# Cross-attention in a fused decoder layer: value products in two blocks of six slots, and output projection of merged units

**Profiler page.** The page is one execution under the profiler, slowest core; times in us unless marked ns, Lnnn a source line. Parts: engine busy times, 40 slices in busy tenths (PEclk is TensorE's granted clock), DMA queues, the critical chain, the costliest instruction groups (busy, mean ns, idle before and its releaser), DMA issues. The chain is left out here.

```text
span 1098.0 us, 28115 instructions
## 1 busy us (share of the span) xinstructions
PE 933.6 (85%) x9336; PEld 768.3 (70%) x9336; DVE 800.9 (73%) x1526; ACT 578.1 (53%) x1188; POOL 599.3 (55%) x665
## 2 busy tenths in 40 slices
PE   3588888888663899999999999999884799999996
PEld 2577777778552677777777777777663588888886
DVE  3588888888747776677767777767663878888885
ACT  1566665755321566776666767666663223333332
POOL 4767668766657655556555566655301544333343
PEclk9699999999985999999999999999997799999998
DMA  4110101100134776676766676666521100000001
GB/s 130 34 27 18 34 17 33 33 17 17 35 86 121 174 178 151 170 177 154 177 161 157 164 178 164 162 164 168 140 49 54 47 5 22 22 21 20 19 19 34
DMA packets 84132, 97.54 MB, mean 89 GB/s; under 512 B 33074, under 2 KB 77172, under 8 KB 80884
## 3 DMA queue, kind: packets, MB, share of 16 engines
q1 hardware_dynamic: 84068, 96.73, 34.8%
HBM read 68.67 MB, written 27.87 MB: 88 GB/s over the span
## 5 line engine op out<-in xcount | busy, mean ns | idle before, releaser
L1122 ACT ACTIVATE PT<-bank 128x448 f32<-128x448 f32 x384 | 206.8, 550 | 142.1 <-PE bank L1006 138.8
L1088 DVE TENSOR_REDUCE nm<-bank 112x1 bf16<-112x375 f32 (+1 forms) x352 | 246.8, 723 | 33.4 <-PE bank L993 32.1
L993 PE MATMUL bank<-KS,QS 126*112 126x375 bf16 x512 | 148.2, 343 | 18.8 <-DVE nm L1088 11.0
L1006 PE MATMUL bank<-QS,KS 127*128 127x112 bf16 x1536 | 139.2, 213 | 7.0 <-DMA QS<-mT 4.5
L1518 POOL TENSOR_TENSOR hT<-h,hT 128x448 fp32r<-128x448 f32 x64 | 79.2, 1271 | 103.7 <-DVE hT L123 103.7
L123 POOL CAST kp<-kf 128x375 bf16<-128x375 f32 x64 | 45.7, 715 | 153.5 <-ACT kf L1157 139.4
L1006 PEld LDWEIGHTS bank<-QS,KS 127*128 127x128 bf16 x1536 | 98.1, 98 | 42.2 <-ACT PT L1122 8.4
L130 PEld LDWEIGHTS bank<-w,hT 128*112 128x112 f32 x768 | 92.0, 175 | 12.5 <-issue 6.0
L130 PE MATMUL bank<-w,hT 128*112 128x256 f32 x768 | 96.8, 281 | 3.3 <-POOL hT L1518 3.1
L971 PE MATMUL bank<-PT,V 128*17 128x112 f32 x3072 | 98.7, 261 | 0.3 <-ACT aT L1127 0.2
L130 PE MATMUL bank<-xp,w 128*128 128x448 f32 x384 | 92.3, 376 | 1.0 <-DVE w L1444 1.0
(11 more groups left out here) (180 smaller groups left out, 2084.2 us busy)
## 6 DMA issues: line engine op xcount, KB each, us to landing
k_parts<-kp SPq DMA_DIRECT2D x32, 562.5 KB, 4.9
KS<-k_parts SPq DMA_DIRECT2D x32, 562.5 KB, 5.4
KS<-k_parts SPq DMA_DIRECT2D x32, 375.0 KB, 6.1
ctxr<-in_ctxT SPq DMA_DIRECT2D x32, 187.5 KB, 4.5
KS<-k_parts SPq DMA_DIRECT2D x32, 187.5 KB, 6.2
q_parts<-qp SPq DMA_DIRECT2D x16, 336.0 KB, 3.6
QS<-q_parts SPq DMA_DIRECT2D x32, 168.0 KB, 5.7
xT<-in_xT SPq DMA_DIRECT2D x16, 224.0 KB, 2.9
```

What stands on the lines that cost most here:

```text
L993: mm = pe.matmul(mx_bank[bank_of(g, h - first)][0:S, 0:SC], QS[kk][jj][0:SHIFT_ROW, h, :], KS[kk][jj][0:SHIFT_ROW, h, :], start=True, stop ...
L1006: mm = pe.matmul(st_bank[slot % 2][:, i * S:(i + 1) * S], KS[k][j][:, u * 4 + i, CHUNK[c]:CHUNK[c] + 128], QS[k][j][:, u * 4 + i, :], star ...
L1088: dve.tensor_reduce(nm[:, first:first + n], src, AX.X, ALU.max, negate=True).then_inc(s["max_done"], 1)
L1122: act.activation(PT[(j * SLOTS + slot) % RING][:, :], st_bank[slot % 2][:, 0:W], ACT.Exp).then_inc(s["pt_done"], 1)
```

**Starting point.**

| what | value |
|---|---|
| median of 3 runs | 1101.99 us (1101.46 to 1105.13) |
| the profiled execution: its own time, its span | 1099.81 us, 1098.0 us |
| PE busy in the whole span | 933.6 us (85%) |
| DVE busy in the whole span | 800.9 us (73%) |
| between 480 and 560 us (attention): PE, DVE, ACT busy | 77.11, 58.08, 55.73 us |
| between 400 and 800 us: PE before a row-score product, waiting for DVE's maxima (L993 for L1088) | 7.1 us, 27 times |
| output projection (L1041) of two consecutive batches starts at | 508.09 and 522.92 us |

**Task.**

```python
# x (32, 112, 256), ctx (32, 375, 128), 16 heads of 16 dims
qh = (q @ Wq + bq).reshape(B, LQ, HEADS, D_K).transpose(0, 2, 1, 3)
kh = (k @ Wk + bk).reshape(B, LKV, HEADS, D_K).transpose(0, 2, 1, 3)
vh = (v @ Wv + bv).reshape(B, LKV, HEADS, D_K).transpose(0, 2, 1, 3)
scores = jnp.einsum('bhqd,bhkd->bhqk', qh, kh) * scale
attn = jax.nn.softmax(scores, axis=-1)
out = jnp.einsum('bhqk,bhkd->bhqd', attn, vh)
concat = out.transpose(0, 2, 1, 3).reshape(B, LQ, D_MODEL)
return concat @ Wo + bo
...
x = _layernorm(x + _L0_xattn_ref(x, ctx_512, ctx_512, ...), axis=-1)
```

**Patch.** The value products go in two blocks of six slots (at slot 7 and at slot 1 of the next batch) and the ring PT has eight buffers. Units 1 and 3 now write their four heads with 32 columns, laid out so that the wanted 16 dims end at partitions 16 to 31 of each group of 32 and the denominator at partition 15. VectorE then spreads the denominators of even and odd units with two shuffles of half the width, joins both, and joins the sums, with two predicated copies; Ln, Exp and the multiplication work on half the width, and the projection takes two products instead of four. TensorE also issues 48 semaphore increments at the start of the stage. The diff, cut to its core:

```diff
+    upper = np.repeat((row[:, None] % 32 >= DK).astype(np.int32), 2 * S, axis=1)
...
-        ... ("V0", [128, 2, CHUNKS, NH, VW], F32)])
+        ... ("V0", [128, 2, CHUNKS, NH * VW + 1], F32)])
...
+def dims_of(v):
+    return v[:, 1:NH * VW + 1].rearrange("p (h d) -> p h d", h=NH)[:, :, 0:DK]
+
+def weighed(v, h):
+    first, last = (h * VW + 1, (h + 1) * VW + 1) if h // 4 % 2 == 0 else ((h + 1) * VW - 2 * DK, (h + 1) * VW)
+    return v[:, first:last]
...
+LEAD = 48
...
-    wo = sb("wo", [128, UNITS, E])
+    wo = sb("wo", [128, UNITS // 2, E])
+    upper = sb("upper", [128, 2, S], I32)
...
-    RING = 6
+    RING = 8
+    BLOCK = SLOTS // 2
...
+    by_unit = aT[:, :].rearrange("p (w r s) -> p w r s", w=2, r=2)
...
             pe.wait_ge(s["w_here"], NW)
+            for _ in range(LEAD):
+                apart(pe, m)
...
-                    mm = pe.matmul(pv_bank[32 * i:32 * i + VW, u * S:(u + 1) * S], V[k][:, j, c, u * 4 + i, :], PT[...][...],
+                    v = weighed(V[k][:, j, c, :], u * 4 + i)
+                    mm = pe.matmul(pv_bank[32 * i:32 * i + v.shape[1], u * S:(u + 1) * S], v, PT[...][...],
...
                         if slot == 1 and there(b - 1, B):
-                            for c in range(CHUNKS):
-                                weigh(b - 1, k if j else nk, 1 - j, SLOTS - CHUNKS + c)
-                        elif slot % CHUNKS == 1 and slot > 1 and there(b, B):
-                            for c in range(CHUNKS):
-                                weigh(b, k, j, slot - 1 - CHUNKS + c)
+                            for n in range(BLOCK):
+                                weigh(b - 1, k if j else nk, 1 - j, BLOCK + n)
+                        if slot == 1 + BLOCK and there(b, B):
+                            for n in range(BLOCK):
+                                weigh(b, k, j, n)
...
-                                for u in range(UNITS):
-                                    mm = pe.matmul(misc[0:S, 0:E], aN[:, u * S:(u + 1) * S], wo[:, u, :], start=(u == 0), stop=(u == UNITS - 1))
+                                for w in range(2):
+                                    mm = pe.matmul(misc[0:S, 0:E], aN[:, w, :], wo[:, w, :], start=(w == 0), stop=(w == 1))
...
                         if there(b - 1, B) and slot == 3:
...
-                            dve.stream_shuffle(zb[:, :], aT[:, :], [DK] * 32).then_inc(s["zb_done"], 1)
+                            for r in range(2):
+                                dve.stream_shuffle(zb[r][:, :, :], by_unit[:, :, r, :], [DK - r] * 32).then_inc(s["zb_done"], 1)
+                            dve.wait_ge(s["zb_done"], b * 4 - 2)
+                            apart(dve, m)
+                            dve.copy_predicated(zb[0][:, :, :], upper[:, :, :], zb[1][:, :, :]).then_inc(s["zb_done"], 1)
+                            dve.copy_predicated(by_unit[:, :, 0, :], upper[:, :, :], by_unit[:, :, 1, :]).then_inc(s["zb_done"], 1)
                         if there(b - 1, B) and slot == 6:
...
-                            dve.tensor_tensor(aN[:, :], aT[:, :], rz[:, :], ALU.mult).then_inc(s["aN_done"], 1)
+                            dve.wait_ge(s["zb_done"], b * 4)
+                            dve.tensor_tensor(aN[:, :, :], by_unit[:, :, 0, :], rz[:, :, :], ALU.mult).then_inc(s["aN_done"], 1)
...
-                                act.activation(lz[:, :], zb[:, :], ACT.Ln).then_inc(s["lz_done"], 1)
+                                act.activation(lz[:, :, :], zb[0][:, :, :], ACT.Ln).then_inc(s["lz_done"], 1)
...
-                                act.activation(rz[:, :], lz[:, :], ACT.Exp, scale=-1.0).then_inc(s["rz_done"], 1)
+                                act.activation(rz[:, :, :], lz[:, :, :], ACT.Exp, scale=-1.0).then_inc(s["rz_done"], 1)
...
-    wo = np.zeros((4, 32, UNITS, E), np.float32)
-    wo[:, 0:DK] = a["L0_xattn_Wo"].reshape(UNITS, 4, DK, E).transpose(1, 2, 0, 3)
+    wo = a["L0_xattn_Wo"].reshape(UNITS // 2, 2, 4, DK, E).transpose(2, 1, 3, 0, 4)
```

More of the change, by code:

```diff
@@ L68, in constants @@
     own_batch = (batch_of[:, None] == np.arange(FT)[None, :] // S).astype(f)
+    upper = np.repeat((row[:, None] % 32 >= DK).astype(np.int32), 2 * S, axis=1)
     own_rows = np.repeat((row[:, None] % LR == np.arange(LR)[None, :]).astype(f)[:, :, None], E // LR, axis=2)
-    return {"c_own_batch": own_batch, "c_own_rows": own_rows, "c_vmask": vmask, "c_ident": ident, "c_masks": np.ascontiguousarray(masks), "c_keep": keep.reshape(128, SEG * S)}
+    return {"c_upper": upper.reshape(128, 2, S), "c_own_batch": own_batch, "c_own_rows": own_rows, "c_vmask": vmask, "c_ident": ident, "c_masks": np.ascontiguousarray(masks), "c_keep": keep.reshape(128, SEG * S)}
 def after(eng, sem, value):
@@ L172, in shared_tiles @@
         + [(f"xp{k}{i}", [128, KE, GT], F32R) for k in range(2) for i in range(2)],
-        [("KS00", [SHIFT_ROW + 1, NH, SC], BF16), ("QS00", [SHIFT_ROW + 1, NH, S], BF16), ("V0", [128, 2, CHUNKS, NH, VW], F32)])
+        [("KS00", [SHIFT_ROW + 1, NH, SC], BF16), ("QS00", [SHIFT_ROW + 1, NH, S], BF16), ("V0", [128, 2, CHUNKS, NH * VW + 1], F32)])
     m.gla = {**g1, **g2}
@@ L297, in values @@
         act.wait_ge(s["v_ps"], i + 1)
-        act.activation(t["V0"][:, 0, i, :, 0:DK], out[:, 0:E].rearrange("p (h d) -> p h d", h=NH), ACT.Identity, scale=t["vmask"][:, i:i + 1]).then_inc(s["v_sb"], 1)
+        act.activation(dims_of(t["V0"][:, 0, i, :]), out[:, 0:E].rearrange("p (h d) -> p h d", h=NH), ACT.Identity, scale=t["vmask"][:, i:i + 1]).then_inc(s["v_sb"], 1)
     if g == 15:
@@ L799, in attention_phase @@
     QS = [[sb(f"QS{k}{j}", [SHIFT_ROW + 1, NH, S], BF16) if k or j else m.att["QS00"] for j in range(2)] for k in range(2)]
-    V = [m.att["V0"], sb("V1", [128, 2, CHUNKS, NH, VW])]
-    RING = 6
+    V = [m.att["V0"], sb("V1", [128, 2, CHUNKS, NH * VW + 1])]
+    RING = 8
+    BLOCK = SLOTS // 2
     HEADS = [(0, 2), (2, 1), (3, 2), (5, 1), (6, 2), (8, 1), (9, 2), (11, 1), (12, 2), (14, 1), (15, 1)]
@@ L809, in attention_phase @@
     aT = sb("aT", [128, W])
[L810 to L813, removed]
+    zb = [sb(f"zb{i}", [128, 2, S]) for i in range(2)]
+    lz = sb("lz", [128, 2, S])
+    rz = sb("rz", [128, 2, S])
+    aN = sb("aN", [128, 2, S])
+    by_unit = aT[:, :].rearrange("p (w r s) -> p w r s", w=2, r=2)
     r2 = sb("r2", [S, E])
@@ L830, in attention_phase @@
     N = PAIRS
-    NW = 7 * 16
+    NW = 8 * 16
     def pieces(p, j):
@@ L864, in _ @@
             sp.dma_start(wo[:, :, :], io["Wo_units"]).then_inc(s["w_here"], 16)
+            sp.dma_start(upper[:, :, :], io["c_upper"]).then_inc(s["w_here"], 16)
             sp.wait_ge(s["ones_done"], 2)
@@ L970, in weigh @@
                 for i in range(4):
-                    mm = pe.matmul(pv_bank[32 * i:32 * i + VW, u * S:(u + 1) * S], V[k][:, j, c, u * 4 + i, :], PT[(j * SLOTS + slot) % RING][:, i * S:(i + 1) * S],
+                    v = weighed(V[k][:, j, c, :], u * 4 + i)
+                    mm = pe.matmul(pv_bank[32 * i:32 * i + v.shape[1], u * S:(u + 1) * S], v, PT[(j * SLOTS + slot) % RING][:, i * S:(i + 1) * S],
                                    start=(c == 0), stop=(c == CHUNKS - 1), skip_group_check=True)
@@ L1054, in _ @@
                     for c in range(CHUNKS):
-                        dve.tensor_copy(V[k][:, j, c, :, DK:DK + 1], vmask[:, c:c + 1].to_broadcast([128, NH, 1]))
+                        dve.tensor_copy(V[k][:, j, c, 0:NH * VW + 1:VW], vmask[:, c:c + 1].to_broadcast([128, NH + 1]))
             def step(p, half, k):
@@ L1128, in step @@
                             if slot == 4:
-                                act.wait_ge(s["zb_done"], b)
-                                act.activation(lz[:, :], zb[:, :], ACT.Ln).then_inc(s["lz_done"], 1)
+                                act.wait_ge(s["zb_done"], b * 4 - 1)
+                                act.activation(lz[:, :, :], zb[0][:, :, :], ACT.Ln).then_inc(s["lz_done"], 1)
                             if slot == 5:
@@ L1162, in step @@
                                 after(act, s["pv_ps"], (q - 3) * SLOTS)
-                                act.activation(V[nk if j == 0 else k][:, 1 - j, i, :, 0:DK], pj[:, 0:E].rearrange("p (h d) -> p h d", h=NH), ACT.Identity, scale=vmask[:, i:i + 1]).then_inc(s["v_sb"], 1)
+                                act.activation(dims_of(V[nk if j == 0 else k][:, 1 - j, i, :]), pj[:, 0:E].rearrange("p (h d) -> p h d", h=NH), ACT.Identity, scale=vmask[:, i:i + 1]).then_inc(s["v_sb"], 1)
             steps(act, -1, 2, N - 4, N + 1, step)
@@ L1626, in laid_out @@
         "ctxT": a["ctx_512"].reshape(B * SC, C).T, "Wk": a["L0_xattn_Wk"][:, by_dim], "Wv": a["L0_xattn_Wv"], "Wq": a["L0_xattn_Wq"][:, by_dim],
-        "Wo_units": wo.reshape(128, UNITS, E), "bk": a["L0_xattn_bk"][by_dim].reshape(KE, 128).T, "bq": a["L0_xattn_bq"][by_dim].reshape(KE, 128).T,
+        "Wo_units": wo.reshape(128, UNITS // 2, E), "bk": a["L0_xattn_bk"][by_dim].reshape(KE, 128).T, "bq": a["L0_xattn_bq"][by_dim].reshape(KE, 128).T,
     })
```

**Estimate beforehand.** VectorE's row maxima were taken to bound slot 9 to slot 5, TensorE alone slot 5 to slot 9. Terms summed to +0.4 to +0.6 us a batch, +12 to +18 us over about 30; lower end taken: 1114 us, range 1088 to 1128.

**Effect.** The kernel now needs 9.4% more time.

The changed kernel takes 1205.85 us in the median (1204.62 to 1211.31), the kernel before 1103.13 us beside it: 1.094 times as long (95% interval 1.090 to 1.098), or 102.7 us more. Its profiled execution has a span of 1204.3 us against 1098.0 us.

The account below looks back on a forecast made before the run.

Parts of the forecast that it names:

- The longer block at slot 1 delays the maximum of group 6 by 0.55 us: Slot 1: the block takes 0.56 us longer, so group 6's maximum, which had waited 0.15 us, starts 0.55 us later.
- VectorE's chain behind it grows by 0.75 us: Behind group 6's maximum: two shuffles and two copies, 1.4 us for 0.66 us; last group's scores start 1.3 us later.
- From group 10 to slot 9, minus 0.95 us for the projection and plus 0.56 us for the longer block: Last group's scores to slot 9: halved projection and longer block leave about 0.9 us of the 1.3 us delay.
- At slots 9 to 11 TensorE keeps 0.3 us of the block that is gone: Slots 9 to 11: the missing block gives TensorE 0.70 us, but waits for maxima leave perhaps 0.3 us.
- The narrower multiplication saves 0.3 us only behind the last maximum: VectorE's multiplication on half the width: saves 0.3 us, but only behind the last maximum.
- The sum: Whole batch: +0.4 to +0.6 us, over about 30 batches +12 to +18 us, of which the lower end was taken.
- The way to the other side, 1081 us: Attention stage: waits absorb VectorE's extra work, TensorE keeps about 0.7 us a batch, 1081 us; chance of faster 0.25.

**Why the prediction was wrong.**

The main cause of the 102.7 us is that VectorE's new work stands in front of row maxima for which TensorE waits: the merge of the units put 1.7 us more of it there, and TensorE, idle for 2.35 us of 4, then ran at half its clock in most batches. The longer blocks of value products are a second, smaller cause; they delay the same maxima further. With the merge alone (blocks of three slots, ring of six) the kernel took 1151.4 us, with the longer blocks alone 1134.3 us, against 1103 us before. With one of the two predicated copies moved behind the maxima and nothing else altered, the time of the changed kernel fell from 1205.9 to 1159.1 us; with the merge alone and that copy moved it took 1096.1 us. The two causes do not simply add: alone they cost 47.8 and 30.8 us, 78.6 us together, 24 us less than both at once. The 48 semaphore increments are not the cause, since the kernel of 1096.1 us has them too.

The row scores are made in 11 groups (0 to 10), and VectorE takes the maximum of each; groups 6 to 10 come between slot 1 and slot 5, groups 0 to 2 from slot 9 on. "Filled" is the changed kernel with products that nobody reads put into the waits before groups 9 and 10, so that TensorE keeps working there.

The prediction was 1114 us in a range of 1088 to 1128 us. The direction was right, the size was not. Point by point, each for one batch of 14.87 us:

- **The longer block at slot 1 delays the maximum of group 6 by 0.55 us.** Right. The change of the block size alone made the stretch from slot 1 to the scores of group 10 0.55 us longer (6.08 against 5.53 us).
- **VectorE's chain behind it grows by 0.75 us.** Mis-sized; this is the first failed term. The scores of group 10 came 2.24 us later, so the chain grew by 1.69 us: from the start of the first shuffle to the start of the next maximum it took 2.15 us where it had taken 0.55 us, and most of the rest is the subtraction behind it (0.62 against 0.55 us). The prediction took 1.4 us for the four half-width instructions, 0.35 us each, and set against them 0.66 us, the duration of the old shuffle, though the next maximum had started 0.55 us after it. From start to start two of the four did take 0.31 and 0.33 us; but the first copy starts 0.15 us after the end of the second shuffle, and the second copy took 1.05 instead of 0.40 us. It took 0.40 us only when GpSimd was idle: moved behind the maxima it always took 0.40 to 0.42 us, and in the last batches, when GpSimd has nothing left, 0.40 to 0.41 us. When a GpSimd instruction was running at its start, the copy ended about 0.27 us after that one had ended (in the changed kernel at 612.62 us: GpSimd's subtraction from 612.53 to 613.41 us, the copy to 613.67 us). A half-width copy of 0.40 us hence waits its turn. I had taken VectorE's durations from rows and not asked who else worked at the time. The Trainium skill ("SBUF — State Buffer", Who interferes with whom) states that a VectorE instruction with two SBUF inputs contends with a GpSimd instruction that reads SBUF, and that the later one waits for the whole of the other; the trace agrees, the copy ending 0.26 to 0.28 us after GpSimd's instruction in all 28 batches in which one was running.
- **From group 10 to slot 9, minus 0.95 us for the projection and plus 0.56 us for the longer block.** Right at full clock: with the stands filled this stretch took 5.54 us, and in a batch of the changed kernel whose clock stayed up 5.55 us, 0.3 us less than before. The merge with the copy moved shortened it by 0.86 us, the block change alone lengthened it by 0.54 us. But in the batch shown of the changed kernel it took 6.96 us, since 1.4 us of it are the half clock. **This is the step that failed worst: the durations behind a new wait were taken from rows at full clock.** By its own terms (scores of group 10 1.3 us later, TensorE there 0.15 us sooner) TensorE would stand for more than a microsecond, and the prediction did not ask what such a stand does to the clock of the work that follows.
- **At slots 9 to 11 TensorE keeps 0.3 us of the block that is gone.** Wrong: it keeps nothing (from the scores of group 0 to slot 1 it took 3.48 us in most batches before and after). The block had filled a wait for the maximum of group 0; without it the profile shows a stand of 0.67 us in its place.
- **The narrower multiplication saves 0.3 us only behind the last maximum.** Right: it took 0.38 us where it had taken 0.68 us, and that is no term of the sum.
- **The sum.** The prediction's terms, 0.55 + 0.75 - 0.95 + 0.56 - 0.3, give +0.6 us; no term stands behind the lower end of +0.4 us, which it took. At full clock the sum should have read 0.55 + 1.69 - 0.32 + 0.00 = 1.92 us, which is the 16.8 us period that the filled kernels and the undisturbed batches of the changed one show. Filled, and without four long stands that come with the filling, the kernel would take 1157 us by an estimate (1188.0 us measured, less the 31.3 us by which four batches exceed 16.8 us). So of the 102.7 us an estimated 54 us are the longer period at full clock, above all TensorE's waits for VectorE, and 49 us the half clock (in 14 batches from 397.06 to 656.47 us the mean period is 18.53 us, 1.7 us above 16.8 us; over 28 batches that would be 48 us).
- **The way to the other side, 1081 us**, needed the waits to absorb VectorE's extra work. With all of it in place they did not: VectorE's only wait in that stretch had been the 0.15 us before group 6. Only the merge alone, with the copy out of the stretch, came out slightly ahead of the kernel before, by 0.4%.

Open: why the half clock comes in some batches of the changed kernel and not in others with the same two stands and the same busy time of TensorE (1.65 and 1.66 us of 4). The pattern of 18.2, 19.4 and 16.8 us was read, not explained. No run has the longer blocks with all of the merge's work behind the maxima.

**What to carry to other kernels.**

Saved work on the busiest engine counts only in the stretch in which that engine sets the pace. Split a period at the waits, and price each new instruction of another engine by whether it stands in front of or behind what is waited for; here moving one copy, 0.4 us by itself and 1.05 us beside GpSimd, by five instructions was worth 47 us. A wait that a change opens in TensorE's stream costs itself and, in most batches here, the work behind it at half clock: read the granted clock behind such a wait, and leave an existing block of products where the engine would wait anyway, as the block of slot 10 was before the change.

**What the runs showed of the hardware that was not expected.**

- Two stands of 1.03 and 1.02 us, with 0.35 us of work between them, brought the half clock (0.50 granted) for about 3 us in one batch, and two of 1.01 and 1.02 us did not in another. With the merge alone and the copy moved, a stand of 1.12 us by itself never brought it; in the changed kernel with the copy moved, a stand of 1.13 us by itself did in some batches (the query projection behind it took 1.75 us) and one of 1.14 us did not in others. 16 small bf16 products (0.63 us) or four of 32-bit floats (1.06 us) in each stand held the clock at full speed in the ordinary batches, at the same period of 16.8 us.
- A predicated copy of 128x224 32-bit values with an integer mask takes 0.40 us alone and up to 1.06 us beside GpSimd. With the merge alone it took 0.70 us when a GpSimd cast ended 0.43 us after its start, and 1.06 us when a GpSimd subtraction ended 0.78 us after its start.
- A TensorE loop of four batches with 64 or more recorded products added per turn stood for 5.7 to 6.9 us once a turn. The Trainium skill ("Runtime: NRT & Kernel Launch", Instruction fetch mechanics) has a taken branch whose target is not in the fetched window wait for a fetch; the stand comes once per turn, which would fit, but it lies some way off the batch's first product and no run here isolates it.
